# Finer steps, score rounds of two banks, separate landing places and a table of ranks in a two-block diffusion transformer

### What does this kernel compute?

```python
# block 0
attn_in = _adaln(x, cond, ln1_w, ln1_b, g1_w, g1_b, b1_w, b1_b)
x = _attn(attn_in, attn_in, sa_wq, sa_wkv, sa_wo, sa_bo) + x        # 16 heads of 64, rotary
cross_in = _adaln(x, cond, ln1_w, ln1_b, g1_w, g1_b, b1_w, b1_b)
x = _attn(cross_in, _ln(context, ca_lnc_w, ca_lnc_b), ca_wq, ca_wkv, ca_wo, ca_bo) + x
h = gelu(_adaln(x, cond, ln2_w, ln2_b, g2_w, g2_b, b2_w, b2_b) @ ff_w1 + ff_b1)
x = h @ ff_w2 + ff_b2 + x
# block 1
sh_msa, sc_msa, sh_x, sc_x, sh_mlp, sc_mlp = split(silu(c) @ W_ada + b_ada, 6)
q, k, v = split(_modulate(_ln(x), sh_msa, sc_msa) @ W_qkv + b_qkv, 3)
x = x + softmax(q k / 4) v @ W_proj + b_proj                        # 16 heads of 16
q, ctx = _modulate(_ln(x), sh_x, sc_x) @ W_q, text_embed @ W_ctx + b_ctx
x = x + softmax(q (ctx W_k) / 4) (ctx W_v) @ W_out + b_out
x = x + gelu(_modulate(_ln(x), sh_mlp, sc_mlp) @ W_fc1 + b_fc1) @ W_fc2 + b_fc2
```

### Which lines change?

1. Steps are divided: the split of a weight chunk (W) into two halves on ACT and DVE, projections Q, K, V and F1 into two PE steps, rotary evictions into the cosine product and the sine product, norms, layer-norm evictions, gelu evictions (FA) and the key evictions of block 1 into two or more steps, and the output projection into eight parts instead of four. The instructions themselves stay.
2. In sa1 a score step fills two banks (`SW` is 2), and waits for the exponentials of those two banks alone.
3. The eight chunks of the first weights land side by side in the still unused second weight buffer, each with a semaphore of its own; the rotary table, the row constants and the modulation weights become SP steps with ranks (RO, RW, MW).
4. A table `TUNE` adds a number to the rank of each kind of step in each stage, and the lengths of the model are revised (shared DMA time, time to change the ACT function table).

```diff
--- before.py
+++ after.py
...
+    "sa0": {"ACT E": 0.7, "ACT LNT_out": -1.5, "ACT V_out": -18.2, "ACT Wa": 0.2, "DVE COEF": 5.2,
+            "DVE K_out": 0.1, "DVE K_t": -1.8, "DVE LN": 2.1, "DVE LNT_out": 5.9, "DVE LX": -7.4, "DVE M": 0.3,
...
+            "SP RW": 0.1, "SP ST": 7.4, "SP WL": -0.3},
+    "ca0": {"ACT LA": 1.2, "ACT N": 0.1, "ACT OT_out": -11.1, "ACT V_out": -0.5, "DVE CX": -0.7, "DVE K_out": 0.3,
+            "DVE LN": -19.4, "DVE LNT_out": 2.2, "DVE LX": 1.3, "DVE M": 1.6, "DVE NO": 2.3, "DVE V_out": 2.7,
+            "DVE W": -0.8, "DVE WO_out": -0.9, "DVE Wa": -0.8, "PE AV": 0.7, "PE CT": -3.7, "PE K+": -4.0,
...
 NE, NPH, NPT = 4, 4, 8
...
+        self.SW = 2 if self.vbias else 4
...
-LANDS = {"LD": 2.6, "WL": 4.0, "ST": 2.2, "H": 2.0}
+LANDS = 2.0
+MOVES = {"LD": 1.2, "WL": 2.3, "ST": 1.2, "H": 1.3, "RO": 1.8, "RW": 4.0, "MW": 11.0}
...
+        self.add("SP", "RO", self.t[0], 0, -32)
         for c in range(len(chunks)):
             self.place_weights(stages[c])
+        self.add("SP", "RW", self.t[0], 0, -22)
+        self.add("SP", "MW", self.t[0], 0, 2, ("DVE", "W", stages[0], 3), ("SP", "RW", self.t[0], 0), ("SP", "WL", stages[0], 7))
         for i in range(MODS):
-            self.add("PE", "MOD", self.t[0], i, -4 + 2 * i, ("SP", "WL", stages[0], 6))
-            self.add("DVE", "MOD_out", self.t[0], i, -4 + 2 * i, ("PE", "MOD", self.t[0], i))
+            self.add("PE", "MOD", self.t[0], i, 8 + 2 * i, ("SP", "MW", self.t[0], 0))
+            self.add("DVE", "MOD_out", self.t[0], i, 8 + 2 * i, ("PE", "MOD", self.t[0], i))
         for i in range(1, 5):
-            self.add("DVE", "COEF", self.t[0], i, 14, *[("DVE", "MOD_out", self.t[0], k) for k in range(MODS)])
+            self.add("DVE", "COEF", self.t[0], i, 30, *[("DVE", "MOD_out", self.t[0], k) for k in range(MODS)])
         for t in self.t:
...
+        prio += tune.get(eng + " " + what, 0) + tune.get("all", 0)
         self.steps[key] = (prio, [x for x in after if x] + [before] * (before is not None))
+
+    def job(self, what, t, i, prio, *after):
+
+        self.add("PE", what, t, i, prio, *after)
+        self.add("PE", what + "+", t, i, prio, ("PE", what, t, i))
+        return "PE", what + "+", t, i
...
             g = flat.index((st, c))
-            free = ("DVE", "W") + flat[g - 2] if g >= 2 else None
+            free = ("DVE", "W") + flat[g - 2] if g >= 10 else None
             old = ("PE", "WO", self.t[(st.index - 2) * NB + NB - 1], self.parts(self.stages[st.index - 2]) - 1) \
                 if st.index >= 2 else ("PE", "MOD", self.t[0], MODS - 1) if st.index else None
-            self.add("SP", "WL", st, c, at - 3, free)
-            self.add("ACT", "W", st, c, at, ("SP", "WL", st, c), old)
-            self.add("DVE", "W", st, c, at, ("ACT", "W", st, c))
+            self.add("SP", "WL", st, c, at - 3, free, ("SP", "MW", self.t[0], 0) if st.index else None)
+            self.add("ACT", "Wa", st, c, at, ("SP", "WL", st, c), old)
+            self.add("ACT", "W", st, c, at, ("ACT", "Wa", st, c))
+            self.add("DVE", "Wa", st, c, at, ("ACT", "W", st, c))
+            self.add("DVE", "W", st, c, at, ("DVE", "Wa", st, c))
 
...
+        return 8 if not st.att or st.rope else 2
 
...
-        self.add("POOL", "XB", t, 0, o + lead["LX"] + 1, ("DVE", "LX", t, 0), ("SP", "ST", T[G - 4], 0) if G >= 4 else ("SP", "WL", st, 5))
-        self.add("PE", "LNT", t, 0, o + lead["LNT"], ("DVE", "LX", t, 0))
-        self.add("ACT", "LNT_out", t, 0, o + lead["LNT"], ("PE", "LNT", t, 0), prev and out("LNT", 0, prev),
...
+                self.add("ACT", "FA", t, 2 * j, n + 0.5, made, ago and out("F1", ago[1], ago[0]),
+                         *(free if not old else []))
+                self.add("ACT", "FA", t, 2 * j + 1, n + 0.5, ("ACT", "FA", t, 2 * j))
+                self.add("ACT", "F1_out", t, j, n + 0.5, ("ACT", "FA", t, 2 * j + 1), *free)
...
+                if not st.rope:
+                    self.add("ACT", "K_out", t, 0, o + n + 0.5, made)
+                    self.add("ACT", "K_out", t, 1, o + n + 0.5, made)
+                else:
+                    self.add("DVE", "K_t", t, i, o + n + 0.5, made)
+                    self.add("DVE", "K_out", t, i, o + n + 0.5, ("DVE", "K_t", t, i))
                     self.add("POOL", "K_out", t, i, o + n + 1, ("DVE", "K_out", t, i))
             old = self.v_before(t)
...
-                           + self.sets[s] for s in range(max(0, s0 - 4), s0)])
+                for j in range(0, 4, st.SW):
+                    self.add("PE", "S", t, (4 * q + j) // st.SW, n + j - 3,
+                             (qk, "Q_out", t, st.groups(q)[-1] if st.rope else 0),
+                             (qk, "K_out", t, q if st.rope else 1),
+                             *[("DVE" if self.sets[s][0].st.diff else "ACT", "D" if self.sets[s][0].st.diff else "E")
+                               + self.sets[s] for s in range(max(0, s0 + j - 4), max(0, s0 + j + st.SW - 4))])
                 for j in range(4):
                     s, i = s0 + j, 4 * q + j
...
             end = at + length(eng, what, t if isinstance(t, Stage) else t.st, i)
-            clock[eng], issued[key], done[key] = end, end, end + (LANDS[what] if eng == "SP" else 0)
+            if eng == "ACT" and what in ("E", "FA"):
+                use = t.st.name if what == "FA" else "exp"
+                end += 1.28 if use != table else 0.0
+                table = use
...
+                moved = max(moved, at) + MOVES[what]
+                done[key] = max(moved, end) + LANDS
             order[eng].append((what, t, i))
...
+        w0_in = [sem(f"w0_in{c}") for c in range(len(chunks[0]))]
...
+        def landing(st, c):
+
+            if st.index == 0:
+                return wsplit[1][:, c // 4, (c % 4) * 2048:(c % 4 + 1) * 2048].bitcast(F32)
+            return wload[chunks_before(st, c) % 2][:, :]
 
...
+                if g >= len(chunks[0]) + 2:
                     sp.wait_ge(w_ready, g - 1)
                 for col_, rows_, n, src in chunks[st.index][c]:
-                    sp.dma_start(wload[g % 2][0:rows_, col_:col_ + n], src).then_inc(w_in[g % 2], 16)
+                    sp.dma_start(landing(st, c)[0:rows_, col_:col_ + n], src)\
+                        .then_inc(w_in[g % 2] if st.index else w0_in[c], 16)
...
-            sp.wait_ge(blank0, 1)
             for what, t, i in plan.order["SP"]:
                 if what == "LD" and t.G > 0:
                     load_x(t)
                 elif what == "WL":
+                    if t.index == 1 and i == 0:
+                        sp.wait_ge(blank0, 1)
                     load_chunk(t, i)
-                    if t.index == 0 and i == 1:
-                        even = ropes[0:64:2].rearrange("p (a c) n -> p a c n", a=2)
-                        odd = ropes[1:64:2].rearrange("p (a c) n -> p a c n", a=2)
...
+                elif what == "RO":
+                    even = ropes[0:64:2].rearrange("p (a c) n -> p a c n", a=2)
+                    odd = ropes[1:64:2].rearrange("p (a c) n -> p a c n", a=2)
+                    for j in range(4):
+                        dst = ropesb[32 * j:32 * j + 32, :, :].rearrange("p (a c) n -> p a c n", a=2)
+                        sp.dma_start(dst[:, :, 1:3, :], even).then_inc(rope_in, 16)
+                        sp.dma_start(dst[:, :, 0, :], odd[:, :, 1, :]).then_inc(rope_in, 16)
+                elif what == "RW":
+                    sp.dma_start(rowsb[:, :, :], rows.partition_broadcast(P)).then_inc(rows_in, 16)
+                elif what == "MW":
+                    sp.wait_ge(w_ready, 4)
+                    load_mod(("g2_w", "b2_w", "W_ada"))
...
-            def split_chunk(ws, c):
+            def split_chunk(ws, c, half):
 
                 at = chunks_before(ws, c)
-                act.wait_ge(w_in[at % 2], 16 * (loads_before(ws, c) + len(chunks[ws.index][c])))
-                if ws.index == 1 and c == 0:
+                if half == 0 and ws.index == 0:
+                    act.wait_ge(w0_in[c], 16 * len(chunks[0][c]))
+                elif half == 0:
+                    act.wait_ge(w_in[at % 2], 16 * (loads_before(ws, c) + len(chunks[ws.index][c])))
+                if half == 0 and ws.index == 1 and c == 0:
                     act.wait_ge(pj_ready, job_of("MOD", plan.t[0], MODS - 1) + 1)
-                elif ws.index >= 2 and c == 0:
+                    act.wait_ge(w_ready, len(chunks[0]))
+                elif half == 0 and ws.index >= 2 and c == 0:
                     act.wait_ge(pj_ready, job_of("WO", plan.t[(ws.index - 1) * NB - 1]) + 1)
-                dst, src = wsplit[ws.index % 2][:, HI, c * CHUNK:(c + 1) * CHUNK], wload[at % 2][:, :]
+                h0 = half * CHUNK // 2
+                dst = wsplit[ws.index % 2][:, HI, c * CHUNK + h0:c * CHUNK + h0 + CHUNK // 2]
+                src = landing(ws, c)[:, h0:h0 + CHUNK // 2]
                 if ws.att and ws.rope and c < 4:
```

(108 more changed lines are left out.)

297 lines of the change are left out of this document (169 added, 128 removed), and 3 rows, old and new, of the table TUNE.

### Where does the old version spend its time?

How to read it: one execution, slowest core, us unless ns; L and a number is a source line. 1 busy time by engine, 2 the same in 40 slices (tenths; PEclk the granted TensorE clock), 3 DMA queues, 4 the chain that set the end, 5 groups by cost and what they waited for, 6 DMA issues and landing times.

```text
span 1319.4 us, 34862 instructions
## 1 busy us (share of the span) xinstructions
PE 1067.9 (81%) x13248; PEld 837.6 (63%) x13248; DVE 946.9 (72%) x2020; ACT 840.5 (64%) x2037; POOL 726.7 (55%) x799
## 2 busy tenths in 40 slices
PE   5688889999989888888889986656666775786998
PEld 4566667777777666666668874444444564665787
DVE  6488887878777887777645569666666788898452
ACT  3467766676666566666645577655557677778554
POOL 3566777787767666655512237555555566556220
PEclk9699899999998899999989997677667777778999
DMA  7557787675664454434512128766777899777100
GB/s 231 137 98 149 129 147 119 116 128 104 115 105 102 87 133 86 76 74 80 100 44 65 42 58 158 146 132 128 132 136 134 135 150 178 144 137 153 49 26 33
DMA packets 445687, 148.31 MB, mean 112 GB/s; under 512 B 408849, under 2 KB 442961, under 8 KB 445521
## 3 DMA queue, kind: packets, MB, share of 16 engines
q1 hardware_dynamic: 445520, 146.08, 57.5%
HBM read 32.77 MB, written 12.58 MB: 34 GB/s over the span
## 4 chain that ended last, share of the span: by engine, by line
PE 48%; DVE 19%; ACT 10%; issue 9%; POOL 7%; DMA 6%; SPq 2%; ACTq 0%; DVEq 0%; POOLq 0%
PE ps_j L1389 19%; PE ps_j L1596 13%; DVE rawmax L1313 6%; PE ps_s L1528 6%; POOL phl L915 5%; DMA probT<-phl 4%; PE ps_s L1545 4%; PE ps_o L1568 3%; ACT prob L1071 3%; DVE t L1241 2%; DVE t L1240 2%; ACT t L1114 2%; PE ps_j L1578 1%; ACT phl L1085 1%; DVE oT L1355 1%
## 5 line engine op out<-in xcount | busy, mean ns | idle before, releaser
L915 POOL TENSOR_TENSOR phl<-prob,phl 128x512 f16<-128x512 f32 (+1 forms) x384 | 443.2, 1171 | 288.8 <-ACT phl L1085 281.1
L1389 PE MATMUL ps_j<-hT,wsplit 128*128 128x256 f16 x2208 | 294.2, 290 | 37.5 <-DVE hT L1259 15.0
L1071 ACT ACTIVATE prob<-ps_s,negmax 128x256 f32<-128x256 f32 (+1 forms) x768 | 273.4, 447 | 57.5 <-DVE negmax L1319 54.4
L1313 DVE TENSOR_REDUCE rawmax<-ps_s 128x2 f32<-128x512 f32 (+1 forms) x384 | 246.4, 671 | 59.3 <-PE ps_s L1545 31.2
L1389 PEld LDWEIGHTS ps_j<-hT,wsplit 128*128 128x128 f16 x2208 | 218.2, 103 | 100.2 <-issue 29.0
L1568 PE MATMUL ps_o<-vaug,probT 128*128 128x65 f16 (+3 forms) x4608 | 166.7, 184 | 59.5 <-DMA probT<-phl 50.6
L1568 PEld LDWEIGHTS ps_o<-vaug,probT 128*128 128x128 f16 (+1 forms) x4608 | 154.8, 99 | 80.0 <-DMA probT<-phl 46.6
L1085 ACT ACTIVATE phl<-prob 128x512 f16<-128x512 f32 (+1 forms) x320 | 191.9, 637 | 4.6 <-DMA probT<-phl 3.7
L1596 PE MATMUL ps_j<-wsplit,oT 128*128 128x256 f16 x1344 | 170.8, 290 | 21.4 <-DVE oT L1355 15.3
L1596 PEld LDWEIGHTS ps_j<-wsplit,oT 128*128 128x128 f16 x1344 | 135.6, 103 | 53.4 <-issue 11.8
L903 POOL TENSOR_TENSOR qk<-t 128x256 f32<-128x256 f32 (+1 forms) x112 | 82.8, 739 | 85.8 <-DVE t L1241 85.2
(11 more groups left out here) (116 smaller groups left out, 1555.0 us busy)
## 6 DMA issues: line engine op xcount, KB each, us to landing
probT<-phl SPq DMA_TRANSPOSE x384, 3.2
x_after_sa<-yt SPq DMA_DIRECT2D x16, 256.0 KB, 2.4
xt<-x_after_sa SPq DMA_DIRECT2D x16, 256.0 KB, 3.1
x_after_ca<-yt SPq DMA_DIRECT2D x16, 256.0 KB, 2.4
xt<-x_after_ca SPq DMA_DIRECT2D x16, 256.0 KB, 2.7
xt<-in_x SPq DMA_DIRECT2D x8, 256.0 KB, 3.1
wload<-in_L_xcond_sa_wkv SPq DMA_DIRECT2D x4, 512.0 KB, 4.2
x_after_ff<-yt SPq DMA_DIRECT2D x8, 256.0 KB, 2.1
```

The costliest lines, as they stand in the source:

```text
L915: g.tensor_tensor(view(phl[s % NPH][:, LO, :]), prob[s % NE][:, 0:st.UN * st.NK].rearrange("p (u n) -> p u n", u=st.UN), view(phl[s % NPH] ...
L1071: last = a.activation(prob[s % NE][:, c], ps_s[i % 4][:, c], ACT.Exp, bias=negmax[s // 2 % 2][:, s % 2, u:u + 1])
L1313: v.tensor_reduce(raw[:, s % 2, 0:st.UN], ps_s[i % 4][:, 0:st.UN * st.NK].rearrange("p (u n) -> p u n", u=st.UN), AX_X, ALU.max, negate=Tr ...
L1389: last = te.matmul(ps_out, lhsT(a_, k, r), rhs(b_, k, r), start=(n == 0), stop=(n == len(todo) - 1))
```

### What were the times without the change?

| | us |
|---|---|
| median of 3 runs | 1320.45 |
| lowest, highest | 1317.73, 1323.17 |
| profiled execution, its own time | 1321.07 |
| its span in the profile | 1319.4 |
| PE matmul busy | 1067.9 (81%) |
| DVE busy | 946.9 (72%) |
| ACT busy | 840.5 (64%) |
| POOL busy | 726.7 (55%) |

### What did the forecast say?

The prediction took the start as bound by an order of waits and the second self attention by latency; 1320 - 12 - 28 - 10 = 1270 us, 8 times in 10 between 1228 and 1315 us.

### Faster or slower?

The edit saved 6.8% of the run time.

| | before | after |
|---|---|---|
| median, us | 1319.09 (4 runs) | 1228.49 (4 runs) |
| lowest, highest, us | 1312.34, 1323.17 | 1224.32, 1235.82 |
| span of the profiled execution, us | 1319.4 | 1225.2 |

The ratio is 0.9324, with a 95% interval of 0.9263 to 0.9385: 90.6 us faster by the medians. The prediction was 1270 us, with a range of 1228 to 1315; the median lies half a microsecond inside its lower end.

A forecast was written before the change was run, and what follows sets the result against it.

The forecast's parts named there:

- Start: Until about 60 us, bound by an order of waits: separate places for first chunks take 12 off 18.4 us.
- Second self attention: Latency-bound stage, 720 to 960 us: with two banks at a time, exponentials cover the other pair's scores; 28 us saved.
- a third of 85 us: Second self attention: ACT waits 2.65 us in each of 32 rounds, 85 us; other jobs fill part, so a third counts.
- the way to a slower kernel: Two-bank score matmuls take as long as four-bank ones, 32 rounds pay 1.2 to 2 us more: about 1345 us; slower 0.10.
- The rest: Everything beyond the start and second self attention: smaller pieces and other ranks add almost no instructions; 10 us saved.
- a late stretch whose DMA queues were loaded: From 960 to 1160 us the DMA queues are at 0.83 and were expected to give little.

### Why was the prediction right in direction and too small?

**Main cause.** The kernel became 90.6 us faster (1319.09 to 1228.49 us), and the largest part is the table of ranks: with it emptied and all else kept, the kernel took 1283.32 us, 54.8 us more. All else together, without ranks, is worth 35.8 us. The ranks of the first self attention alone brought back 39.4 of these (1243.93 us). They save no instruction (35191 with and without them); they reorder the engines' lists. Over six of that stage's eight batches the PE's four largest waits for DVE to free one of the two shared PSUM banks sum to 24.7 us without ranks and to 8.1 us with them. Without ranks the PE idled for 40.3 us of the whole stage and its matmuls ran at a mean granted clock of 0.95; in the kernel after, with all ranks, it idled for 15.3 us at 0.99, and was busy for 95% of the stage. The ranks also make good what the rest of the change spoils there: against the kernel before, the stage behind its first store became only 17.3 us shorter, since without ranks it was 22.4 us longer.

**Start: 12 us forecast, right in place and size, but not safe by itself.** I took 12 us off an order of waits for the weights' own landing places. The first store came 12.7 us earlier, and 16.1 us earlier when only the landing places, the moved loads and the plan's revised lengths were kept. Of the 12.7 us 6.7 are idle time of the PE. The other 6.0 are busy time: about as many matmuls (835 and 837) took less, at a granted clock of 0.97 instead of 0.89, which the forecast had not counted. In the kernel with only those parts kept the gain was gone by the end of the first self attention (432.1 us, against 430.1 before), and its 12.2 us were won in the cross attention. That the total matched the forecast was chance; the order behind the start decided whether it was kept.

**Second self attention: 28 us forecast, 33.4 us by the traces, of which the two-bank rounds give about 20.** I said that the second pair's exponentials would cover the first pair's scores, and took a third of 85 us. With rounds of four banks put back, and all else kept, the stage took 21.1 us more and the kernel 19.5 us, and the PE waited for exponentials there for 46.1 us instead of 17.6. So the rounds do what I said, in the order that the ranks give. But that the size came out is in part luck. ACT's wait for the shift was 54.4 us in that stage before, not 85, and fell by 15.5 us; the PE waited for exponentials as long before as after (18.0 and 17.6 us), and its largest saving, 37.3 us less waiting for transposed probabilities, I had not named. The stage does not need the ranks: without them, it took 259.1 us with two-bank rounds and divided steps, and 294.7 us with neither. The price of the rounds, named as the way to a slower kernel, was real too: a round of two banks takes the PE as long as one of four (2.08 and 2.09 us), and with two-bank rounds the PE was busy in the stage for 37.2 us more than with four-bank rounds put back. What failed in that rival is that this time had to lengthen the stage; the PE had 100.8 us idle there before, and it fitted in.

**The rest: 10 us forecast, 48.1 us measured.** This is the step that failed. I sized finer steps and ranks by the instructions that they add, "almost none", and by a late stretch whose DMA queues were loaded. Block 0 got no term of its own: behind the first store the PE idled there for 70.1 us, and its clock was 0.98 and 0.94 in the two attentions. Its three stages gave 46.0 us: 26.4 us of idle time, 15.3 us of busy time in the two attentions, whose clock rose to 0.99, and 4.3 us in the feed-forward stage, whose stretch held 42 matmuls fewer. The finer steps, which I had put beside the ranks, are the smaller part: with each divided operation one unit again the kernel took 1240.05 us, 11.6 us more. The runs' 95% intervals, 0.9362 to 0.9448 of the time before and 0.9263 to 0.9385 for the kernel after, overlap, and their widths leave anything from nearly nothing to some 20 us for them.

The forecast was 41.5 us too high, most of it by this term (38.1 us by the traces). That the measured time still lies in the range, half a microsecond above its lower end of 1228 us, is luck.

**Clock.** The granted clock has two levels, 1.2 and 2.4 GHz, and the means above are mixtures of them. In the cross attention of block 0 the mean rose from 0.94 to 0.99 as the PE's idle time fell from 35.7 to 24.0 us, and PE busy fell by 8.3 us for about as many matmuls. The Trainium skill's page "TensorE: Matmul & The Clock Gate", What's actually happening, says that the default state is throttled and that activity releases it; these rows agree. In the second self attention the clock stayed at 0.70 while the PE's idle time fell from 100.8 to 37.1 us; no run shows what held it there.

**Left open.** Emptying the ranks made the first self attention 22.4 us slower than before the change, and with only the landing places and the new lengths kept it was 18.1 us slower. So something in the new plan costs that stage time which the ranks win back; the plan's new lengths and the moved modulation work are candidates, and neither was undone by itself. Each part was taken out while the ranks chosen for the whole stayed, which can overstate it.

### What carries over to other kernels?

Where each engine runs a fixed list in order, size a new order by the idle time and the lowered clock of the engine that bounds each stage, not by the instructions that change: in the first self attention, behind its first store, the ranks took out 25.0 us of idle PE time, and 14.7 us of busy time as the clock rose from 0.95 to 0.99. Look first at who frees the buffers that all work shares, as here the two PSUM banks. And measure a start-up gain at the end of the next stage: one that shows at the first store can be gone at the last.

### What did the runs show of the hardware?

The granted clock did not follow the PE's busy share: in the second self attention it was 0.70 with the PE busy for 66% of the stage (before) and 0.70 with 86% (after), while the cross attention of block 0 had 0.94 at the same 86% before. And float32 score matmuls on two row groups of 32 cost the PE as much time as on four, wherever in that stage they ran: rounds of two took 2.08 us at some places and 1.13 us at others, rounds of four 2.09 and 1.15 us. With half the banks in a round, and so twice the rounds, the stage's score matmuls kept the PE busy for 95.4 us instead of 53.5.
